# Four groups ahead of the first counting chunk, reversed chunk order, and a spread general path in a two-layer graph network

## The edit

- The first four groups run before the head's spans are computed and before its first chunk; each of the five stage ends moves by four groups, and the tail has two groups instead of six.
- The range index of a block's limits is found by a scaled addition of a large constant and its subtraction (three operations on 128x26 numbers) instead of a comparison with 99 bounds (128x2574 numbers) and a reduction.
- The chunks of a window are built from its last nodes to its first; tables, stored parts and the place in the buffer are turned accordingly.
- The rows of a window's first two dense steps are loaded before the wait for its stored counts; the counts follow the wait.
- Layer 0: one general step after each of the 20 late groups instead of four after every fourth. Layer 1: two general steps in every four groups of the first 40 groups, ahead of the dense steps, and none at the end.

The diff, cut; the body of `spans` is the one that stood in line before.

```diff
--- before.py
+++ after.py
@@ -63,8 +63,8 @@
...
-TAIL_GROUPS = NGG - STAGE * HW - 8 * PARTS - STEPS
-assert STEPS == 4 * PARTS and CD * CH == WN and 2 * FG >= CH and TAIL_GROUPS == 6
+TAIL_GROUPS = NGG - 4 - STAGE * HW - 8 * PARTS - STEPS
+assert STEPS == 4 * PARTS and CD * CH == WN and 2 * FG >= CH and TAIL_GROUPS == 2
@@ -75,7 +75,7 @@
...
-    return STAGE * (w + 1) + 8 * PARTS
+    return 4 + STAGE * (w + 1) + 8 * PARTS
@@ -104,7 +104,8 @@
...
-    c[:, C_BS:] = CJ * np.arange(HW * CH)
+    turned = np.arange(HW * CH).reshape(HW, CH)[:, ::-1].reshape(-1)
+    c[:, C_BS:] = CJ * turned
@@ -112,8 +113,8 @@
...
-    d[:, D_LIM] = CD * k
-    d[:, D_LIM + 1] = CD * k + CD - 1
+    d[:, D_LIM] = CD * turned
+    d[:, D_LIM + 1] = CD * turned + CD - 1
@@ -343,20 +344,23 @@
...
-            def load_step(rows_dram, w, t):
+            def load_counts(w, t):
                 q = t % 2
-                place(q)
                 sp.dma_start(lin_a[:, q].rearrange("p f n j -> p f (n j)"),
...
                                  "f p n -> p f n")).then_inc(s_lin[q], 16)
-                load_rows(rows_dram, t, s_lin[q])
+
+            def load_step(rows_dram, w, t):
+                place(t % 2)
+                load_counts(w, t)
+                load_rows(rows_dram, t, s_lin[t % 2])
...
                 sp.wait_ge(s_kept, credit[s_kept] + 16 * n)
-                sp.dma_start(a_dram[n], scratch[:, n % 2 * JP * PW:(n % 2 + 1) * JP * PW]).then_inc(s_kept, 16)
+                sp.dma_start(a_dram[w * PARTS + PARTS - 1 - f], scratch[:, n % 2 * JP * PW:(n % 2 + 1) * JP * PW]).then_inc(s_kept, 16)
@@ -367,8 +371,13 @@
...
             for w in range(HW):
+                for t in range(2):
+                    place(t)
+                    load_rows(x, t, s_lin[t])
                 sp.wait_ge(s_kept, credit[s_kept] + 16 * PARTS * (w + 1))
-                for t in range(STEPS):
+                for t in range(2):
+                    load_counts(w, t)
+                for t in range(2, STEPS):
                     load_step(x, w, t)
@@ -377,10 +386,10 @@
...
                 sp.wait_ge(s_zd[q], 16 * (NW // 2))
+            fallback(z_dram)
             for w in range(HW):
...
                     load_step(z_dram, w, t)
-            fallback(z_dram)
@@ -438,20 +447,17 @@
...
-                pe.transpose(psA[:, e], k_lo[:, e], ident[:])
-                mm = pe.transpose(psA[:, 512 + t * P:512 + (t + 1) * P], k_v[:, e], ident[:])
+                pe.transpose(psH[:, e], k_lo[:, e], ident[:])
+                mm = pe.transpose(psZ[:, e], k_v[:, e], ident[:])
...
-            pe.wait_ge(s_span, 1)
-            for k, (a, n) in enumerate(((0, NH), (1, NH), (2, NW), (3, NW))):
-                pe.transpose(psT[0:1, k * 128:k * 128 + n], span[0:n, a:a + 1], ident[0:n, 0:n])
-            pe.matmul(psT[0:1, 127:128], span[0:NW, 4:5], onec, start=True, stop=True).then_inc(s_spanT, 1)
...
+            pe.wait_ge(s_nd, 16)
...
-            pe.matmul(psS[0:1, 0, 0:NGG], onec, t1[:, G0:], start=True, stop=True).then_inc(s_tp, 1)
+            pe.matmul(psS[0:1, 1, 0:NGG], onec, t1[:, G0:], start=True, stop=True).then_inc(s_tp, 1)
@@ -467,6 +473,15 @@
...
+
+            def turn_spans():
+
+                pe.wait_ge(s_span, 1)
+                for k, (a, n) in enumerate(((0, NH), (1, NH), (2, NW), (3, NW))):
+                    pe.transpose(psT[0:1, k * 128:k * 128 + n], span[0:n, a:a + 1], ident[0:n, 0:n])
+                pe.matmul(psT[0:1, 127:128], span[0:NW, 4:5], onec, start=True, stop=True).then_inc(s_spanT, 1)
+                pe.wait_ge(s_tabh, 1)
+                pe.load([wins], tabh[0:1, 2 * (NH + NW):2 * (NH + NW) + 1])
@@ -689,8 +704,13 @@
...
                             finish_one(row_of(i)[3])
+                        if i in general:
+                            fallback(l, general.index(i) % 2)
                 if l == 0:
+                    for i in range(4):
+                        one_group(i)
+                    turn_spans()
                     chunk_row()
@@ -706,17 +726,14 @@
...
                     with pe.Fori(0, STEPS // 2):
-                        four()
+                        four(general=(1, 3))
                     with pe.Fori(0, HW):
...
                             four(dense=True)
-                with pe.Fori(0, STEPS // 4):
-                    four()
-                    with pe.Fori(0, 2):
-                        fallback(l, 0)
-                        fallback(l, 1)
+                with pe.Fori(0, STEPS // 4 + l):
+                    four(general=(0, 1, 2, 3) if l == 0 else ())
                 for i in range(TAIL_GROUPS):
@@ -758,12 +774,10 @@
...
             link(v.tensor_reduce(lim[:, 1, T:NT], tmp, AX.X, ALU.max))
-            v.wait_ge(s_k, 16)
-
-            link(v.tensor_tensor(
-                cmp_, lim.rearrange("p a t -> p (a t)").unsqueeze(2).to_broadcast([P, 2 * NT, NW - 1]),
-                wt[:, 1:NW].unsqueeze(1).to_broadcast([P, 2 * NT, NW - 1]), ALU.is_ge))
-            v.tensor_reduce(cnt, cmp_, AX.X, ALU.add).then_inc(s_g, 1)
+            lims_ = lim.rearrange("p a t -> p (a t)")
+            link(v.tensor_scalar(cnt, lims_, 1.0 / WN, 0.5 / WN - 0.5, ALU.mult, ALU.add))
+            link(v.tensor_scalar(cnt, cnt, MAGIC, None, ALU.add))
+            v.tensor_scalar(cnt, cnt, MAGIC, None, ALU.subtract).then_inc(s_g, 1)
             v.wait_ge(s_tp, 5)
@@ -787,40 +801,9 @@
...
+            v.memset(psA[:, 512:], 0.0)
+            v.memset(lin_x[:, :, :, D:RW], 1.0)
             v.wait_ge(s_nd, 16)
-            v.wait_ge(s_limT, 1)
-            th = tabh[0:1, 0:2 * (NH + NW)].rearrange("o (n c) -> o n c", c=2)
-            for q, n in enumerate((NH, NW)):
...
-            v.wait_ge(s_keysT, 1)
-            link(v.tensor_copy(key[:, 0, :], psA[:, 0:HK]),
-                 v.tensor_copy(key[:, 1, :], psA[:, 512:512 + HK]))
-            link(v.memset(key[:, 1, HB:HK], -1.0))
-            v.wait_ge(s_spanT, 1)
-            for q in range(2):
-                v.tensor_copy(th[:, 0:NH, q], psT[0:1, q * 128:q * 128 + NH])
-                v.tensor_copy(th[:, NH:, q], psT[0:1, (2 + q) * 128:(2 + q) * 128 + NW])
-            link(v.tensor_copy(tabh[0:1, 2 * (NH + NW):], psT[0:1, 127:128]))
-
@@ -842,10 +824,10 @@
...
-            link(v.tensor_copy(t4[:, :, 3], psS[0:1, 0, 0:NGG]))
-            v.memset(psA[:, 512:], 0.0)
-            v.memset(lin_x[:, :, :, D:RW], 1.0).then_inc(s_set, 1)
+            v.tensor_copy(t4[:, :, 3], psS[0:1, 1, 0:NGG]).then_inc(s_set, 1)
...
+            v.wait_ge(s_w, 16 * 11)
+            v.wait_ge(s_k, 16)
@@ -863,6 +845,43 @@
...
+
+            def spans():
+
+                v.wait_ge(s_limT, 1)
+                th = tabh[0:1, 0:2 * (NH + NW)].rearrange("o (n c) -> o n c", c=2)
+                for q, n in enumerate((NH, NW)):
...
+                v.wait_ge(s_keysT, 1)
+                link(v.tensor_copy(key[:, 0, :], psH[:, 0:HK]),
+                     v.tensor_copy(key[:, 1, :], psZ[:, 0:HK]))
+                link(v.memset(key[:, 1, HB:HK], -1.0))
+                v.wait_ge(s_spanT, 1)
+                for q in range(2):
+                    v.tensor_copy(th[:, 0:NH, q], psT[0:1, q * 128:q * 128 + NH])
+                    v.tensor_copy(th[:, NH:, q], psT[0:1, (2 + q) * 128:(2 + q) * 128 + NW])
+                link(v.tensor_copy(tabh[0:1, 2 * (NH + NW):], psT[0:1, 127:128]))
+                v.sem_inc(s_tabh, 1)
+                v.load([wins], tabh[0:1, 2 * (NH + NW):2 * (NH + NW) + 1])
@@ -972,8 +991,9 @@
...
                 v.reg_alu(part, part, 10, ALU.logical_shift_right)
-                v.reg_alu(at_a, part, -PART, ALU.mult)
-                v.reg_add(at_a, at_a, kept)
+                v.reg_alu(at_a, part, PART, ALU.mult)
+                v.reg_alu(at_a, at_a, kept, ALU.subtract)
+                v.reg_add(at_a, at_a, PART - 1)
                 v.reg_alu(at_a, at_a, CD * SJ, ALU.mult)
@@ -1107,12 +1127,17 @@
...
                             finish_one(row_of(i)[3])
+                        if i in general:
+                            fallback(l)
                     if w is not None:
...
                 if l == 0:
+                    for i in range(4):
+                        group(l, i, GB)
+                    spans()
                     chunk_row()
@@ -1129,20 +1154,18 @@
...
                             four(w=w)
+                    fallback_start()
                 else:
+                    fallback_start()
                     with v.Fori(0, STEPS // 2):
-                        four()
+                        four(general=(1, 3))
                     with v.Fori(0, HW) as w:
...
                             four(w=w)
-                fallback_start()
-                with v.Fori(0, STEPS // 4):
-                    four()
-                    with v.Fori(0, 2):
-                        fallback(l)
-                        fallback(l)
+                with v.Fori(0, STEPS // 4 + l):
```

(36 more changed lines are left out.)

## The program it belongs to

```python
N_NODES, N_EDGES, D = 12500, 200000, 256
dst = sorted((12500 * uniform(200000) ** 2.0).astype(int32))   # src is permuted along
def _sage_conv(x, src, dst, W_l, b_l, W_r):
    msgs = x[src]
    agg = jax.ops.segment_sum(msgs, dst, num_segments=N_NODES)
    deg = jax.ops.segment_sum(jnp.ones((src.shape[0],), x.dtype), dst, num_segments=N_NODES)
    mean = agg / jnp.maximum(deg, 1.0)[:, None]
    return mean @ W_l + b_l + x @ W_r
h = jax.nn.relu(_sage_conv(x, src, dst, W1_l, b1, W1_r))
h = jax.nn.relu(_sage_conv(h, src, dst, W2_l, b2, W2_r))
x = _layernorm(x + (h @ W3 + b3), axis=-1)
```

## The kernel as it stood

| measure | before |
|---|---|
| median of 3 runs (lowest to highest) | 3986.97 us (3972.55 to 3996.03) |
| profiled execution: time / span | 3963.16 us / 3961.4 us |
| granted TensorE clock, mean | 0.886 |
| PE (matmul) busy | 2990.6 us (75%) |
| DVE (VectorE) busy | 1477.0 us (37%) |
| POOL (GpSimd) busy | 2415.5 us (61%) |
| ACT (ScalarE) busy | 486.3 us (12%) |
| DMA, mean rate | 165 GB/s |

### Profiler output for the unedited kernel

The page is one execution under the profiler, slowest core; times in us unless marked ns, Lnnn a source line. Parts: engine busy times, 40 slices in busy tenths (PEclk is TensorE's granted clock), DMA queues, the critical chain, the costliest instruction groups (busy, mean ns, idle before and its releaser), DMA issues.

```text
span 3961.4 us, 61687 instructions
## 1 busy us (share of the span) xinstructions
PE 2990.6 (75%) x13209; PEld 2421.2 (61%) x13210; DVE 1477.0 (37%) x3299; ACT 486.3 (12%) x1411; POOL 2415.5 (61%) x2455
## 2 busy tenths in 40 slices
PE   4767787788788788778755777787877877877866
PEld 2445566567566566667644556666766766766755
DVE  7545444444444444422322323232332222322322
ACT  2000000000000100101100111111111111111112
POOL 3556556466566566656655666666666666666654
PEclk7788999899899989989878889889989989988987
DMA  3233565466466466566564335656656656656654
GB/s 83 89 112 114 174 195 173 150 196 191 146 194 207 131 201 191 161 198 188 171 185 119 103 110 170 185 166 184 188 158 185 189 152 197 186 147 190 191 175 148
DMA packets 496438, 652.86 MB, mean 165 GB/s; under 512 B 184189, under 2 KB 414579, under 8 KB 493140
## 3 DMA queue, kind: packets, MB, share of 16 engines
q0 software_dynamic: 117504, 321.02, 27.3%
q1 hardware_dynamic: 298036, 254.07, 21.0%
q10 hardware_dynamic: 80800, 76.82, 6.6%
HBM read 581.29 MB, written 70.40 MB: 165 GB/s over the span
## 4 chain that ended last, share of the span: by engine, by line
PE 19%; another core or an unknown queue 16%; issue 13%; DVEq 9%; DVE 4%; ACT 3%; POOL 2%; DMA 2%; PEld 1%; ACTq 1%; SPq 0%; PEldq 0%
PE ps L486 12%; PE ps L557 3%; POOL ring L405 2%; DVEq L893 2%; DVE oh L905 1%; DMA scratch<-in_x 1%; DVE acc L883 1%; PE psY L634 1%; PE psY L601 1%; PE psT L648 1%; DVEq L1043 1%; DVEq L887 1%; DVEq L905 1%; DVEq L890 1%
## 5 line engine op out<-in xcount | busy, mean ns | idle before, releaser
L486 PE MATMUL ps<-ring,oh 128*125 128x257 f32 (+1 forms) x6416 | 1756.4, 427 | 633.7 <-DVE oh L905 337.3
L486 PEld LDWEIGHTS ps<-ring,oh 128*125 128x125 f32 x6416 | 1317.8, 211 | 980.1 <-issue 758.3
L405 POOL DMA_INDIRECT ring<-in_x,scol x1224 | 1212.3, 990 | 877.8 <-PE ps L486 456.2
L405 POOL DMA_INDIRECT ring<-z_rows,scol x1224 | 1202.6, 982 | 644.1 <-issue 330.5
L905 DVE SCALAR_TENSOR_TENSOR oh<-dcol,cf,iota 128x500 f32<-128x500 int16 x802 | 594.2, 741 | 1393.6 <-remote 617.7
L557 PE MATMUL ps<-scratch 128*125 128x257 f32 (+1 forms) x2000 | 512.7, 402 | 57.0 <-DMA scratch<-in_x 32.1
L557 PEld LDWEIGHTS ps<-scratch 128*125 128x125 f32 x2000 | 471.1, 297 | 97.0 <-issue 39.3
L883 DVE TENSOR_TENSOR acc<-ps,acc x806 | 340.2, 422 | 310.7 <-issue 288.1
L531 PE MATMUL psB<-oh 128*128 (+1 forms) x540 | 170.6, 412 | 177.4 <-DVE oh L947 121.4
L1210 ACT COPY work<-psY 125x256 f32<-125x256 f32 x100 | 37.3, 373 | 1549.0 <-PE psY L590 663.0
L601 PEld LDWEIGHTS psY<-work,w 128*128 128x128 f32 x1600 | 209.7, 204 | 19.2 <-issue 12.4
(11 more groups left out here) (119 smaller groups left out, 1123.4 us busy)
## 6 DMA issues: line engine op xcount, KB each, us to landing
scratch<-counts SPq DMA_DIRECT2D x200, 312.5 KB
scratch<-in_x SPq DMA_DIRECT2D x114, 512.0 KB
scratch<-z_rows SPq DMA_DIRECT2D x114, 512.0 KB
counts<-scratch SPq DMA_DIRECT2D x25, 1250.0 KB
work<-in_x ACTq DMA_DIRECT2D x200, 125.0 KB
ring<-in_x,scol POOLq DMA_INDIRECT x1224
ring<-z_rows,scol POOLq DMA_INDIRECT x1224
scratch<-in_x SPq DMA_DIRECT2D x114, 128.0 KB
```

The costliest lines, as they stand in the source:

```text
L405: pool.indirect_dma_start(ring[:, slot, b, 0:D], None, rows_dram, bass.IndirectOffsetOnAxis(scol[:, n - C0:n - C0 + 1], 0)).then_inc(rows[ ...
L486: mm = pe.matmul(psA[0:WN, bass.ds(bank, W)], oh[:, 2 * (slot % 2) + later, b, :], ring[:, slot, b, 0:W], start=(b == 0), stop=(b == nb - 1))
```

## A guess before measuring

Bound by one in-order weave of VectorE marks, TensorE products and gathers, standing still at the start and late general steps. Gains 15 + 15 + 20 + 5 = 55 us, so 3932 us; range 3890 to 3975 us.

## On the chip

The edit hardly moved the run time (+0.42%).

The changed kernel is slower: 4006.20 us in the median of 29 runs (3984.26 to 4030.72), against 3989.99 us for the kernel before beside it on the same chip (29 runs, 3970.25 to 4013.83). The ratio is 1.0042, with a 95% interval of 1.0026 to 1.0059, some 17 us. Forecast were 3932 us and a range of 3890 to 3975 us.

A forecast was written before the change was run, and what follows sets the result against it.

The forecast's parts named there:

- the start: Spans and first chunk: range index cut by 5 us, gathers issued during spans and chunk; 15 us gained in all.
- the spread general steps: Late in each layer: less than half of some 95 us of PE waits regained, 15 us layer 0, 20 us layer 1.
- early rows: At each window's start: loading its first rows early gives perhaps 5 us more.
- the largest chunk only moves to the end of the first stage, where it stalls the ring in its turn: First window, reversed chunk order: VectorE's count of chunk work stays; no separate cost, inside the 15 us for the start.
- the ring: At the start: what gathers fill; full for long, so none is issued beyond 72 us; four groups ahead let them refill it.
- a way to the other side: Both layers' spread steps wait for own loads, late large chunks delay first window's counts; near 3995 us, held unlikely, slower 0.04.

## Review

### Why the prediction was wrong

**What it forecast.** A gain of 55 us: 15 at the start, 35 by the spread general steps, 5 by rows loaded early. Measured was a loss of 17 us (4006.20 us against 3989.99 us, ratio 1.0042, interval 1.0026 to 1.0059). The sign was wrong.

**The main cause: building the chunks from a window's last nodes to its first costs 22 us.** With the chunks forward again and all else as changed, the kernel took 3984.05 us, ratio 0.9986 (0.9960 to 1.0012); the difference of the two ratios is 0.0056, give or take 0.003. With the early rows undone as well, the same edit gave 0.0069. This is what makes the change slower than the kernel before: with order and early rows undone it is faster (3976.43 us, 0.9957, interval 0.9929 to 0.9986).

**The step that failed** is "the largest chunk only moves to the end of the first stage, where it stalls the ring in its turn". It put the reversed order at no price of its own, inside a sum of 15 us gained at the start; the runs show 22 us lost. The price is shown, the way it arises is not. One account, argued from the traces, is this. At the start the chunk ran while the ring was full and TensorE was at 1.2 GHz anyway (mean granted clock 0.51 between 50 and 75 us in the kernel before). Moved, it and the next longest stand among groups: between 300 and 470 us TensorE is at 1.2 GHz for 85 us instead of 34 us, and 68 gathers are issued instead of 99. With forward order in the changed kernel it is 51 us and 90 gathers. The Trainium skill, "TensorE: Matmul & The Clock Gate", section "Part 1: The HAM clock gate (the "warmup" mystery)", says that the throttled clock is the array's default state and that activity releases it. The rows here show this only in part: in the kernel before, the clock stayed at 0.50 from 54 to 72 us although matmuls went on all the while (TensorE busy for 15.20 of the 18 us).

This stretch does not explain the loss by itself. Over the whole execution the mean granted clock is 0.888 after and 0.886 before. And part of what the stretch costs only gives back what the short chunks at the front had won: with the parts of the first window alone turned it looks the same (82 us at 1.2 GHz, 66 gathers), and the gathers of group 60 start at 487.6 us, in forward order at 472.8 to 487.9 us in three traces.

Nor is the place settled. Turning the parts of the first window alone cost 0.0028 (11 us), of the other four windows alone 0.0011 (4 us), each smaller than its uncertainty of about 0.0035. The traces lean the other way: the reversal adds on average some 13 us up to group 60 and some 23 us in the four later windows, but single executions scatter by 10 to 20 us. Why the later windows, whose chunks are nearly equal, should lose at all stays open. The one register instruction that the reversal adds per chunk is not the whole of it: added to forward order, it moved the ratio from 0.9986 to 0.9991, uncertain by 0.003.

**The rest of the start gave nothing.** Two arguments failed. First, the three small operations for the range index did take 5 us off VectorE, as forecast, but not off the path: SyncE still issued loads of weights and other constants until 20.26 us, the limits were read back at 27.01 us instead of 26.17 us, and the spans, which had covered this load before, now stood behind it, so that VectorE waited 6.55 us where it had not waited before. With the order of the chunks, the early rows and the four groups ahead undone, and the rounding and the spans behind the limits kept, VectorE still waited 5.16 us there, and the first chunk began at 51.70 us (on a chip 2% slower), against 50.83 us in the kernel before. Second, the four groups ahead let gathers run during spans and first chunk, as forecast, but gathers were not what the groups waited for: between 75 and 480 us of the kernel before, 66 us of TensorE's waits are put down to VectorE's marks and none to a gather. Without the four groups ahead the ratio was 0.9939, with them 0.9957 (both in forward order and without early rows), the same within the intervals.

**The early rows did not give their 5 us, and probably cost.** SyncE issues in order, behind a store that waits for the last chunk, so the rows go out 0.4 us after the store, not ahead of it; with them behind it, the counts, which wait for the store, go out 5.87 us after it at the second window instead of 4.40 us. From store to first dense product it took 12.1 us there instead of 10.65 us; with the early rows undone, 10.46 us. In time this is 6 us (1.0042 against 1.0026) or 12 us (0.9986 against 0.9957, in forward order); neither alone is clear of its interval. The Trainium skill, "DMA: Bandwidth & Descriptors", section "Queues, rings and completion order", says that a transfer's semaphore lands only after every earlier write of the same DMA engine; the counts, issued behind the rows, are indeed what PE waits for after the change (40.6 us in five waits), where it waited for rows before (32.1 us in five).

**The spread general steps were right, the size a little high.** Forecast were 35 us. The kernel that keeps little but them (and the rounding with the moved spans, which did nothing at the start) has a ratio of 0.9939, a gain of 0.0061 or 24 us, interval 0.0035 to 0.0087. Taken back out of the changed kernel, the spreading left 1.0142 instead of 1.0042, 40 us more. In the traces the last stretch of layer 0 is 2 to 6 us shorter (15 us forecast) and that of layer 1 15 us (20 us forecast), and the 48 groups at the front of layer 1, which now carry its general steps, take as long as before.

**The sum by ratios.** From 1.0000 by the spread general steps to 0.9939; with the four groups ahead 0.9957; with early rows 0.9986; with the reversed order 1.0042: -24, +7, +12 and +22 us. The first two ratios are from different chips, and +7 and +12 us are within the noise; -24 and +22 us are clear of it. The prediction named a way to the other side, near 3995 us, and held it unlikely: spread steps that each wait for their own load, and late long chunks, each eating what the other parts give. The first half did not happen, as the spreading gained; the second is what the main cause comes to, although by which path is open.

### What to carry to other kernels

Work that is moved has to be priced anew where it lands, even if its amount stays the same: ask what runs there and what stops. A lead at an early point of the trace is no gain until the work put off has been done. An operation that gets faster gains only up to the next thing that ends the same wait, here a queue that was still busy issuing loads, and a load whose wait other work had covered until that work was moved. A load put ahead of a wait in program order is early only if nothing ahead of it in that queue waits for the same event.

### What was not expected of the hardware

- One register instruction ahead of VectorE's copy lengthens the idle time before it by 0.09 us (0.57 to 0.66 us, tenth part of the 125 copies from below, in every trace with and without it), yet 125 of them changed the ratio by 0.0005 only, uncertain by 0.003.
- From the gathers of group 284 to the end of layer 0 the core loaded instructions 33 times after the change and 8 times before; the last stage was shorter all the same. The spread steps are not the main reason: with the general steps four in a row again the changed kernel still loaded 28 times there.
- Two chips differed by 2% with the same kernel (3993 and 4069 us), more than the 55 us that the whole change was to give.
